# A two-layer graph network: the closing merge rebuilt with its rows sent during the last batches, the edge loops cut to their steps, and three operations of the middle block moved

**Trace summary.** One profiled execution on the slowest core, in us unless ns is written; L12 is line 12 of the kernel. 1 busy time (PEld: TensorE's weight loads), 2 busy tenths in 40 slices (PEclk: granted clock), 3 DMA queues, 4 the chain that ended last, 5 costly groups with the idle time before them and its releaser, 6 DMA issues. The chain is left out here.

```text
span 4456.8 us, 103736 instructions
## 1 busy us (share of the span) xinstructions
PE 3347.1 (75%) x22476; PEld 2904.4 (65%) x22477; DVE 3212.1 (72%) x9861; ACT 2645.2 (59%) x7864; POOL 3133.2 (70%) x3294
## 2 busy tenths in 40 slices
PE   6899999999999999999646666666666666666661
PEld 4788888888888888888635555555555555555551
DVE  4888888888888888888855565555556555555557
ACT  3666666666666666666267666666666666666650
POOL 1777777777777777777417777777777777777771
PEclk8999999999999999999767877777778777777875
DMA  3544444444444444444322222222222222222223
GB/s 94 119 114 111 114 113 114 113 115 113 114 113 110 115 114 113 112 115 111 78 72 60 60 59 60 59 60 59 60 59 60 59 59 60 59 60 59 60 58 89
DMA packets 456705, 384.06 MB, mean 86 GB/s; under 512 B 308419, under 2 KB 401318, under 8 KB 456458
## 3 DMA queue, kind: packets, MB, share of 16 engines
q0 software_dynamic: 106256, 232.59, 23.5%
q1 hardware_dynamic: 349482, 146.10, 13.1%
q10 hardware_dynamic: 720, 3.21, 0.2%
HBM read 367.45 MB, written 14.15 MB: 86 GB/s over the span
## 5 line engine op out<-in xcount | busy, mean ns | idle before, releaser
L670 POOL DMA_INDIRECT gat_rows<-table,src_k x1614 | 1534.3, 951 | 491.9 <-issue 462.4
L670 POOL DMA_INDIRECT gatv_rows<-table,src_k x1614 | 1531.5, 949 | 493.4 <-issue 469.0
L831 PE MATMUL gatv_msg<-we,gatv_attrT 128*128 128x132 f32 x3540 | 721.2, 286 | 19.8 <-issue 6.5
L873 PE MATMUL gatv_agg<-gatv_val,gatv_hot 128*128 128x201 f32 x3540 | 709.8, 336 | 23.9 <-DVE acc L1091 19.6
L873 PE MATMUL gat_agg<-gat_val,gat_hot 128*128 128x144 f32 x3540 | 696.2, 346 | 1.2 <-DVE acc L1091 1.2
L833 PE MATMUL gatv_msg<-xr,gatv_hotT 128*128 x3540 | 695.0, 278 | 0.0
L873 PEld LDWEIGHTS gat_agg<-gat_val,gat_hot 128*128 128x128 f32 x3540 | 628.0, 246 | 5.1 <-issue 1.8
L758 ACT ACTIVATE gat_hotT<-gat_hotT_ps 128x384 bf16<-128x384 f32 x590 | 283.6, 481 | 565.2 <-PE gat_hotT_ps L808 564.2
L740 ACT ACTIVATE gat_hot<-iota,gat_place 128x128 f32<-128x128 f32 x1770 | 577.5, 390 | 68.6 <-PE gat_agg L873 57.6
L873 PEld LDWEIGHTS gatv_agg<-gatv_val,gatv_hot 128*128 128x128 f32 x3540 | 586.8, 192 | 34.0 <-issue 32.9
L831 PEld LDWEIGHTS gatv_msg<-we,gatv_attrT 128*128 128x128 f32 x3540 | 539.9, 192 | 80.7 <-issue 77.3
(11 more groups left out here) (269 smaller groups left out, 5777.5 us busy)
## 6 DMA issues: line engine op xcount, KB each, us to landing
gatv_attrT<-in_attrT SPq DMA_DIRECT2D x590, 96.0 KB
gatv_val<-in_attr SPq DMA_DIRECT2D x590, 96.0 KB
gatv_rows<-table,src_k POOLq DMA_INDIRECT x1614
gat_rows<-table,src_k POOLq DMA_INDIRECT x1614
gat_res<-resets_r SPq DMA_DIRECT2D x118, 60.5 KB
gatv_res<-resets_r SPq DMA_DIRECT2D x118, 30.2 KB
gatm_own<-table POOLq DMA_DIRECT2D x7, 476.0 KB, 4.3
m_own<-table SPq DMA_DIRECT2D x7, 462.0 KB, 7.0
```

The source lines that it names most:

```text
L670: pool.indirect_dma_start(rows[:, at:at + RW], None, lay.table, bass.IndirectOffsetOnAxis(t.src_k[:, group * GS + j:group * GS + j + 1], 0 ...
L831: pe.matmul(out, attrT[q][:, j * P:(j + 1) * P], t.we[:, :, :].rearrange("k h r -> k (h r)"), start=True, stop=False)
L873: ins = pe.matmul(agg[q % 2][:, 0:VW], hot[c.slot][:, s, :], val[c.slot][:, s, :], start=j == 0, stop=j == GS - 1)
```

**Starting point.**

- time, median of 3: 4446.71 us (4443.95 to 4448.38)
- profiled execution: 4458.45 us, span 4456.8 us, mean granted TensorE clock 0.861 of full
- busy share: PE 75%, PEld 65%, DVE 72%, ACT 59%, POOL 70%
- GpSimd's gathers (L670): 1614 per loop, busy 951 and 949 ns each, about 0.30 us between them
- first loop: last gather issued, last sum added: about 2130, 2166 us
- middle block: about 2166 to 2316 us
- second loop: first gather, last sum added: 2317, 4374 us
- closing merge: 4374 us to the end of the span
- DMA in the stretch 2160 to 2180 us (loads of 3.3 MB in rows of 528 B): 170 GB/s
- DMA in the stretch 4300 to 4320 us (second loop): 58 GB/s

**Reference program.**

```python
h = relu(layernorm(x))
x = x + gatv2_graphnorm(h)        # 4 heads x 32; edge attributes (64); graph norm over the nodes
h = relu(layernorm(x))
x = x + relu(gat(h))              # 8 heads x 16

# in both layers, per destination node and head:
alpha = exp(score - max(score)) / (sum(exp(score - max(score))) + 1e-16)
out   = sum(alpha * rows[src]) + bias
```

**Change tried.**

1. The steps are counted exactly (586) and the last batch holds only the one step that exists, in both loops; one turn of three batches more is taken out of the counted loop and written out.
2. The closing merge is replaced: SyncE sends all own rows (3.3 MB) and all input rows (3.2 MB) to SBUF, and the bias, behind its last load of the second loop. The factors are made for all 49 windows in one set of operations; then seven chunks of five wide operations (two scalings, the join, bias, clip with residual), with two result buffers.
3. Middle block: the own rows are scaled by VectorE, not GpSimd; mean and spread of a node come from `bn_stats` on VectorE, not from a sum on VectorE and a square with accumulation on ScalarE; the transposed rows are copied out of PSUM by ScalarE, not VectorE; `x1` is stored through ScalarE's queue in two parts, not SyncE's in four.

```diff
+STEPS = GROUPS + WINDOWS - 1
+BATCHES = -(-STEPS // NG)
+TURNS = BATCHES // RING - 1
...
-                    if cc:
+                    if cc and cc.holds(q):
                         sums(cc, q)
...
             run(sp, load)
+            if not edge:
+                sp.dma_start(t.own1[:, :, :], lay.table.rearrange("(w p) d -> p w d", p=P)).then_inc(t.last_in, 16)
+                sp.dma_start(t.x1[:, :].rearrange("p (w d) -> p w d", d=D), lay.x_in.rearrange("(w p) d -> p w d", p=P)).then_inc(t.last_in, 16)
+                sp.dma_start(t.bias1[:, :], bc(io.bias1, P, D)).then_inc(t.last_in, 16)
...
-            pool.wait_ge(vec, ALPHA)
-            for r in range(CHUNKS):
-                pool.tensor_tensor(rows[:, chunk(r), :, 0:C], rows[:, chunk(r), :, 0:C],
-                                   bc(fac[:, 1, chunk(r), :].unsqueeze(3), P, CH, H, C), ALU.mult).then_inc(looped, 1)
...
             def normalise(q):
-                act.wait_ge(centred, 2 * (q + 1))
+                act.wait_ge(centred, q + 1)
...
-                    act.activation(hn[q % 2][:, i, :], x[:, w, :], ACT.Relu, bias=nm[:, w:w + 1])
-                    ins = act.activation(junk[:, w * D:(w + 1) * D], x[:, w, :], ACT.Square, bias=nm[:, w:w + 1], accum_out=var[:, w:w + 1])
+                    ins = act.activation(hn[q % 2][:, i, :], x[:, w, :], ACT.Relu, bias=nm[:, w:w + 1], scale=2.0)
...
             def scale(r):
                 a = sums[:, chunk(r), :, 0:C]
                 dve.tensor_tensor(a, a, bc(fac[:, 0, chunk(r), :].unsqueeze(3), P, CH, H, C), ALU.mult).then_inc(scaled, 1)
+                b = rows[:, chunk(r), :, 0:C]
+                dve.tensor_tensor(b, b, bc(fac[:, 1, chunk(r), :].unsqueeze(3), P, CH, H, C), ALU.mult).then_inc(looped, 1)
...
-                dve.tensor_reduce(nm[:, quad(q)], x[:, quad(q), :], AX, ALU.add).then_inc(centred, 1)
-                dve.wait_ge(centred, 2 * q + 1)
-                dve.tensor_scalar(nm[:, quad(q)], nm[:, quad(q)], -1.0 / D, None, ALU.mult).then_inc(centred, 1)
+                for w in range(quad(q).start, quad(q).stop):
+                    dve.bn_stats(stats[:, w, :], x[:, w, :]).then_inc(counted_nodes, 1)
+                dve.wait_ge(counted_nodes, quad(q).stop)
+                dve.scalar_tensor_tensor(nm[:, quad(q)], stats[:, quad(q), 1], -1.0, stats[:, quad(q), 4], ALU.mult, ALU.subtract).then_inc(centred, 1)
```

More of the change, by code:

```diff
@@ L65 @@
 WEIGHTS = 4
+KEPT = {8: (0, 32)}
 PARTS = [(0, 4), (4, 16), (16, 28), (28, 40), (40, 49)]
@@ L527, in exists, with holds, missing, ends_at @@
         return not isinstance(self.no, int) or self.no < BATCHES
+    def holds(self, q):
+        return not isinstance(self.no, int) or self.no * NG + q < STEPS
+    def missing(self):
+        return max((self.no + 1) * NG - STEPS, 0) if isinstance(self.no, int) else 0
+    def ends_at(self):
+        return (self.no + 1) * NG - self.missing() if self.missing() else (self.no + 1) * NG
 def behind(b, n):
@@ L547, in later @@
     at = b.after((q + n) // NG) if q + n >= NG else b
-    if at.exists():
+    if at.holds((q + n) % NG):
         do(at, (q + n) % NG, *more)
@@ L700, in load @@
                         skip_runtime_bounds_check_because="counts of groups")[1]
-                    for q in range(NG):
+                    for q in filter(b.holds, range(NG)):
                         if b.some_before:
@@ L838, in turn_scores @@
             def turn_scores(c):
-                pe.wait_ge(scored, (c.no + 1) * (NG if edge else 1))
+                pe.wait_ge(scored, c.ends_at() if edge else c.no + 1)
                 if c.some_before:
@@ L971, in scores_gat @@
                     dve.wait_ge(scored, b.no)
-                dve.wait_ge(msg_made, (b.no + 1) * NG)
+                dve.wait_ge(msg_made, b.ends_at())
                 dve.tensor_reduce(raw[:, :, :], msg[b.slot][:, 0:3 * HG].rearrange("p (g k h) -> p g h k", k=3, h=H), AX,
                                   ALU.add).then_inc(msg_added, 1)
-                for q in range(NG):
+                for q in filter(b.holds, range(NG)):
                     need = needed(b.no * NG + q)
@@ L1116, in before_reduce @@
                 if c and q == 4:
-                    weigh_rows(c, 1)
+                    if c.holds(1):
+                        weigh_rows(c, 1)
                     rescale(c)
             def after_reduce(c, cc, q):
-                if cc and q < 2:
+                if cc and q < 2 and cc.holds(q + 3):
                     weigh_rows(cc, q + 3)
@@ L1124, in after_reduce @@
                     weigh_rows(c, 0)
-                if c and q == 4:
+                if c and q == 4 and c.holds(2):
                     weigh_rows(c, 2)
@@ L1133, in batch @@
                     before_weigh(c, cc, q)
-                    if edge and b.exists():
+                    if edge and b.holds(q):
                         weigh(b, q)
                     before_reduce(c, q)
-                    if edge and b.exists():
+                    if edge and b.holds(q):
                         reduce(b, q)
@@ L1413, in _ @@
                     normalise(q - 1)
+                if q >= 3:
+                    keep_h(q - 3)
                 if q - 1 in ROOTED:
                     root(ROOTED[q - 1])
+                if q - 1 in KEPT:
+                    store_input(*KEPT[q - 1])
             normalise(QUADS - 1)
             root(len(TRIO) - 1)
+            for q in range(QUADS - 3, QUADS):
+                keep_h(q)
+            store_input(32, WINDOWS)
         @block.vector
@@ L1566, in _ @@
                 add_input(q)
-                if q >= 3:
-                    keep_h(q - 3)
                 if q in SPREADS:
@@ L1573, in _ @@
                         stage_rows(i)
-            for q in range(QUADS - 3, QUADS):
-                keep_h(q)
             spreads(len(TRIO) - 1)
@@ L1579, in _, with finish @@
                     stage_rows(i)
[L1582 to L1587, removed]
+def finish(nc, kit, io, t, lay):
+    H, C, R, RW, VW = lay.H, lay.C, lay.R, lay.RW, lay.VW
     with ExitStack() as ctx:
         def sb(name, shape):
-            return kit.sb(n + name, shape, F32, ctx)
+            return kit.sb("f_" + name, shape, F32, ctx)
         def sem(name):
[L1593 to L1628, removed]
@@ new lines, in sem @@
+            return kit.sem("f_" + name)
+        raw, sl, seen, old, new, den = (sb(k, [P, WINDOWS, H]) for k in ("raw", "sl", "seen", "old", "new", "den"))
+        down, fac = sb("down", [P, 2, WINDOWS, H]), sb("fac", [P, 2, WINDOWS, H])
+        res = [sb(f"res{i}", [P, CH, D]) for i in range(2)]
+        acc = t.acc[:, :].rearrange("p (w v) -> p w v", v=VW)
+        sums = acc[:, :, 0:RW].rearrange("p w (h r) -> p w h r", r=R)
+        own = t.own1[:, :, :].rearrange("p w (h r) -> p w h r", r=R)
@@ L1629, in merge, with chunk @@
+        a_dst = lay.dst_table[:, :].rearrange("p (w h) -> p w h", h=H)
+        vec, grown = sem("vec"), sem("grown")
+        scaled, looped, joined, biased = sem("scaled"), sem("looped"), sem("joined"), sem("biased")
+        made, stored = sem("made"), [sem("stored_even"), sem("stored_odd")]
+        SCORE, DOWN, ALPHA = 2, 7, 12
         block = ctx.enter_context(nc.Block())
+        def chunk(r):
+            return slice(r * CH, (r + 1) * CH)
         @block.sync
         def _(sp):
-            sp.dma_start(bias[:, :], bc(lay.bias_out, P, D)).then_inc(loaded, 16)
@@ L1635, in store @@
[L1635 to L1664, removed]
-                    pool.dma_start(x2[slot][:, :, :], lay.x_in[rows, :].rearrange("(w p) d -> p w d", p=P)).then_inc(own_in[slot], 16)
-            load(0, 0)
-            load(1, 1)
-            with pool.Fori(1, (CHUNKS - 1) // 2) as i:
-                load(2 * i, 0)
-                load(2 * i + 1, 1)
-            load(CHUNKS - 1, 0)
+            for r in range(CHUNKS):
+                sp.wait_ge(made, r + 1)
+                at, full = r * CH * P, CH if r < CHUNKS - 1 else CH - 1
+                sp.dma_start(io.out[at:at + full * P, :].rearrange("(w p) d -> p w d", p=P), res[r % 2][:, 0:full, :]).then_inc(stored[r % 2], 16)
@@ L1674, in _ @@
+            sp.dma_start(io.out[NODES - LASTW:NODES, :], res[(CHUNKS - 1) % 2][0:LASTW, CH - 1, :]).then_inc(stored[(CHUNKS - 1) % 2], 16)
+            for e in range(2):
+                sp.wait_ge(stored[e], 16 * ((CHUNKS + 1 - e) // 2 + (1 if (CHUNKS - 1) % 2 == e else 0)))
         @block.scalar
         def _(act):
-            def chunk(r):
-                if edge:
-                    for half in range(2):
-                        act.wait_ge(turned_ready, 2 * r + half + 1)
-                        at, w = half * 4, 4 - half
-                        act.activation(meanT[0:DE, at * P:(at + w) * P], turned[half][0:DE, 0:w * P], ACT.Copy).then_inc(meanT_ready, 1)
-                    act.wait_ge(vec, r * DONE + MES)
```

(163 more changed lines are left out.)

41 lines of the change are left out of this document (25 added, 16 removed).

**After the run.** Faster: a run takes 1.2% less time than it did.

The changed kernel took 4392.28 us (median of 4 runs, 4390.26 to 4394.22) against 4446.95 us before (4 runs, 4443.95 to 4448.38): a ratio of 0.9878, 95% interval 0.9861 to 0.9895, or 54.7 us less.

What follows compares the result with a forecast made beforehand. It took GpSimd's gathers, one every 1.25 us, to bound both edge loops, leaving only drains, middle block and closing merge to gain: 29 + 14 + 5 + 4 = 52 us, so 4395 us, between 4382 and 4411 us.

Steps and rivals of the forecast that it cites:

- Closing merge: From the end of the last loop to the end of the span: 83 us before, about 54 us after, 29 us less.
- The forecast's 35 operations: Closing merge: each of seven chunks keeps five wide operations of 1.1 us, put down as 37 us in all.
- Nothing inside the loops can move the time: Both edge loops: GpSimd issues a gather every 1.25 us without a break, so no change inside them counts.
- its way to a slower time: Second loop's end: 6.6 MB sent hold back last gathers some 40 us, merge waits too; about 4455 us, chance 0.02.
- a few microseconds of it: Last gathers of the second loop: a little hold-up by the sends is likely and lies in the range.
- Drains: After each loop's last gather: four of the last batch's five steps go, 7 us a loop, 14 us for both.
- the forecast's 7 us: Second loop's last batch: four sums of about 1.2 us and four score additions of 0.6 us go.
- the first loop drains alike: End of the first loop: same saving as the 7 us of the second, making 14 us for both.
- The row from which the forecast counted 32 us: Second loop's drain before the change: 32 us taken from the last landing to the last added sum.
- Middle block: Between the loops: 5 us less from row scaling on VectorE and 4 us less from the node loop.
- the node loop: Middle block: from ScalarE's 3.41 us per quad to near 3.1 us, held by a chain; 13 quads give 4 us.
- The forecast's 21 us for 21 operations: Middle block: seven more wide operations on VectorE, all at full pace, make 21 instead of 26 us, 5 us less.

**Why the prediction held, and where its terms were off.**

The main cause of the 54.7 us is that VectorE has less to do in the closing merge: with the rows sent ahead as now, but the merge's operations as before, the kernel took 4417.60 us, 25.3 us more. Undone one at a time, the new merge with its sends is worth 25.3 us (4417.58 against 4392.28 us), the cut last batches 19.5 us, the middle block 11.7 us; together 56.5 us. In the traces the stretches that the change shortens give 31.0 + 18.1 + 11.2 = 60.3 us, and the stalls of the last gathers take back 5.5 us: 54.8 us.

- *Closing merge, forecast 29 us from shorter work and hidden loads: right.* It fell from 83.5 to 52.5 us. The chunks of before were a single line of dependent operations on VectorE, 10.2 us each: six wide ones of 1.1 us, a dozen small ones, and an exponential that VectorE waits for. After, the small ones are done once for all windows (10.9 us) and a chunk is five wide ones, 5.14 us. 7 x 10.2 - 7 x 5.14 - 10.9 = 24.5 us; the 6.9 us by which the load at the head delayed the merge make up the rest. The forecast's 35 operations at 1.1 us are 38.5 us, not the 37 us that it put down; they took 7 x 5.14 = 36.0 us.
- *Hiding the loads gains nothing by itself.* With the old merge reading from rows sent ahead the kernel took 4417.60 us, with the old merge loading by itself 4417.58 us: 6.9 us came off the head of the merge, 7.4 us went onto the last gathers. What makes the sends worth having is that all windows' rows lie in SBUF at once, without which the factors can't be made in one set of operations.
- *"Nothing inside the loops can move the time": wrong.* The loops go at the pace of GpSimd's gathers, so whatever slows those gathers moves the end. The 6.6 MB were sent while GpSimd still gathered; DMA went from 59 to 265 GB/s, and GpSimd waited 5.5 us longer for five landings. The prediction named this collision as its way to a slower time, with a bound of 40 us, and kept a few microseconds of it in its range; it left it out of its sum. With the sends held back to the last landing the gathers ran 5.5 us quicker, but the kernel took 4390.73 us, only 1.5 us less, because SyncE was still issuing the last send when the loop's other engines were done (4.64 us of waiting).
- *Drains, forecast 14 us for both (four sums and four score additions less in each): right in kind, too small.* 9.5 and 8.6 us in the traces; with the empty steps back the kernel took 19.5 us more. In the second loop the last batch itself gave 6.8 us, from its first score addition to the last sum (18.85 to 12.08 us), much as the forecast's 7 us. The missing 1.9 us lie in the batch before it: TensorE turned and multiplied one-hot rows for the empty steps ahead of a sum that was wanted (VectorE's wait for it was 1.44 us before, 0.41 us after), and TensorE's granted clock happened to be lower before (0.50 against 1.00 at the place of another wait, 0.73 us before and none after), which the change does not explain. That the first loop drains alike was assumed; its 9.5 us were not taken apart. The row from which the forecast counted 32 us is the landing of the last group but one, not the last, which came 5 us later; the difference between the kernels does not hang on it.
- *Middle block, forecast 5 us from row scaling and 4 us from the node loop: right, and one term was missing.* Scaling and joining went from 26.5 to 22.6 us, 3.9 us, since a wide VectorE operation takes 1.08 us, and 2.58 us, started every 2.50 us, while GpSimd scales rows at 17.61 / 7 = 2.52 us each. The forecast's 21 us for 21 operations go by 1.0 us each; at the 1.09 us that it names they are 22.9 us. The Trainium skill states in "SBUF — State Buffer", section "SBUF: two separate sides", that VectorE and GpSimd share a pair of ports, and that of a VectorE instruction with two inputs in SBUF and a GpSimd instruction that reads SBUF the one that starts first holds the pair to its end while the other waits; the trace agrees, 2.50 us to 2.52 us. The node loop went from 41.5 to 37.3 us, from 3.41 to 3.1 us a quad (four windows): ScalarE, which had set its pace, waits for statistics now, as forecast. The missing term is the block's end: from the last staged rows to the first gather of the next loop 13.2 us before, 9.9 us after, 3.3 us. Two thirds of the input rows now go out during the node loop through ScalarE's queue instead of behind the table on SyncE's; this part was not tried alone.
- *The sum.* 29 + 14 + 9 = 52 us were forecast. Each term was a little too small (31.0, 18.1, 11.2) and the stalls, left out, were 5.5 us, so that 4395 us came out 2.7 us above the measured 4392.28 us, inside 4382 to 4411 us. The nearness owes something to two errors that cancel.
- *Reading the two traces against each other.* Their spans differ by 64.4 us, the medians by 54.7 us. Whoever had booked the 6.8 us by which the first loop's rows have landed sooner would most likely have explained what the change did not do: the profiled execution of before was 11.7 us above its own median, and the three parts undone make up the 54.7 us without it.

**What to carry to other kernels.**

Before hiding a load, ask which engine sets the pace where it is hidden, and what that engine moves through the DMA engines: here 6.9 us of load taken from the end cost 5.5 to 7.8 us of slower gathers, and only the regrouping of work that the early rows made possible paid. In a closing stretch with one line of dependent operations, count operations, not bytes: doing the small ones once over all windows halved the chunk. The empty steps of a padded last batch fall into the drain, where nothing hides them: eight of them cost 19.5 us here.

**What the runs showed of the hardware that was not expected.**

- A DMA issue can hold its engine for long. SyncE issued the own rows in 0.59 us, but the input rows behind them took 11.74 us and the bias, 64 KB, 12.54 us (9.58 and 11.71 us when they were sent later); the bias began when the rows before it had not yet landed. At the end of a block that is a wait for everyone: 4.64 us when the sends were held back. What holds SyncE, no run shows. The Trainium skill states in "DMA: Bandwidth & Descriptors", section "Issuing engines are not separate DMA queues", that the time to issue is usually small beside the transfer; here it was 12.54 of the 17.2 us in which the bias landed.
- The same section of the Trainium skill states that transfers started by different engines run on the same 16 DMA engines and interleave. The trace agrees: five groups of GpSimd's gathers came 0.4 to 2.1 us late while SyncE's rows moved; in the two kernels without early sends no gather was late there.
- A reciprocal of 392 elements per partition took 2.60 us on VectorE, of 196 elements 1.38 us, while a product of 392 elements took 0.57 us.
- TensorE's granted clock shows in VectorE's waits. The three small products that bring a batch's first maxima took 1.4 us at 0.50 of full (1.2 GHz) and 0.8 us at 1.00 (2.4 GHz); VectorE waited 0.73 us for them at the one and not at all at the other, and one execution of the kernel with the empty steps put back has both, one batch apart.
